# Masked counts in float16, squared once, and degrees as the diagonal of m'm

**Trace summary.** The page is one execution under the profiler, slowest core; times in us unless marked ns, Lnnn a source line. Parts: engine busy times, 40 slices in busy tenths (PEclk is TensorE's granted clock), DMA queues, the critical chain, the costliest instruction groups (busy, mean ns, idle before and its releaser), DMA issues.

```text
span 924.2 us, 13715 instructions
## 1 busy us (share of the span) xinstructions
PE 809.4 (88%) x4710; PEld 421.3 (46%) x4710; DVE 673.7 (73%) x1006; ACT 472.9 (51%) x532; POOL 158.7 (17%) x160
## 2 busy tenths in 40 slices
PE   2876867583359999999999999999999999999998
PEld 0433442243124445555555555555555555555553
DVE  7999979878866677666676767666676767666673
ACT  3878815244413465544555555544555555544550
POOL 3898926534510000000000000000000000000000
PEclk9999869595669999999999999999999999999999
DMA  9988703201102332222222332222222332222112
GB/s 356 406 314 320 289 4 133 92 1 46 45 0 110 141 115 91 93 91 91 91 91 113 121 128 91 91 91 91 91 91 113 118 130 92 91 91 91 46 46 91
DMA packets 29115, 109.48 MB, mean 118 GB/s; under 512 B 3360, under 2 KB 3488, under 8 KB 28064
## 3 DMA queue, kind: packets, MB, share of 16 engines
q1 hardware_dynamic: 29088, 109.13, 31.3%
HBM read 75.56 MB, written 33.55 MB: 118 GB/s over the span
## 4 chain that ended last, share of the span: by engine, by line
PE 69%; ACT 1%; DVE 1%; issue 0%; ACTq 0%
PE psum L1152 61%; PE psum L1143 8%; ACT xring L518 1%; DVE gout L880 0%; ACT region_a L546 0%; DVE s L951 0%; ACT aop L546 0%; ACTq L583 0%
## 5 line engine op out<-in xcount | busy, mean ns | idle before, releaser
L1152 PE MATMUL psum<-tt,aop 128*128 128x512 f16 x1344 | 302.3, 383 | 29.7 <-ACT region_a L546 17.9
L1152 PE MATMUL psum<-tt,region_a 128*128 128x512 f16 x1344 | 297.6, 379 | 0.8 <-DVE gout L880 0.8
L1152 PEld LDWEIGHTS psum<-tt,aop 128*128 128x128 f16 x1344 | 131.4, 99 | 185.7 <-issue 37.2
L1152 PEld LDWEIGHTS psum<-tt,region_a 128*128 128x128 f16 x1344 | 130.1, 98 | 153.3 <-issue 1.7
L889 DVE SCALAR_TENSOR_TENSOR gout<-psum,w_back,gout 128x512 f32<-128x512 f32 x96 | 71.9, 749 | 70.3 <-PE psum L1152 70.3
L880 DVE SCALAR_TENSOR_TENSOR gout<-psum,w_back,xring 128x512 f32<-128x512 f32 x128 | 95.3, 746 | 35.1 <-PE psum L1152 31.2
L587 ACT ACTIVATE s<-psum 128x512 f32<-128x512 f32 x28 | 16.7, 597 | 152.6 <-PE psum L1143 152.6
L897 DVE TENSOR_TENSOR region_a<-region_a 128x1024 f16<-128x1024 f32 x56 | 68.6, 1226 | 32.9 <-ACT region_a L578 32.9
L997 PE MATMUL psum<-tt,ident 128*128 128x512 f32 x128 | 69.9, 699 | 25.0 <-ACT tt L429 25.0
L1143 PEld LDWEIGHTS psum<-w,region_a 128*128 128x128 f16 x1344 | 79.7, 98 | 13.4 <-issue 0.5
L1143 PE MATMUL psum<-w,region_a 128*128 128x128 f16 x1344 | 84.2, 219 | 0.0
(11 more groups left out here) (154 smaller groups left out, 760.2 us busy)
## 6 DMA issues: line engine op xcount, KB each, us to landing
xring<-in_x_dram SPq DMA_DIRECT2D x96, 512.0 KB, 4.6
out_dram<-gout SPq DMA_DIRECT2D x64, 512.0 KB, 2.6
region_a<-in_x_dram SPq DMA_DIRECT2D x32, 512.0 KB, 5.9
gout<-in_L_gnn_gumbel_dram SPq DMA_DIRECT2D x4, 1024.0 KB, 6.2
tt<-in_L_gnn_gumbel_dram SPq DMA_DIRECT2D x2, 1024.0 KB, 8.0
xring<-in_L_gnn_gumbel_dram SPq DMA_DIRECT2D x2, 1024.0 KB, 11.5
gout<-in_adj_dram SPq DMA_DIRECT2D x1, 64.0 KB, 4.1
bias_c<-in_L_gnn_bias_dram SPq DMA_DIRECT2D x1, 0.5 KB, 15.9
```

The source lines that it names most:

```text
L1152: mm = nc.tensor.matmul(bank, a[:, j * P:(j + 1) * P], tt[:, t, part, j, :], start=(opens and j == 0 and a is hi and part == 0), stop=(j = ...
```

**Timings so far.**

| what | before |
|---|---|
| median of 3 runs (lowest to highest) | 925.15 us (924.78 to 925.26) |
| the profiled execution: its time, its span | 925.98 us, 924.2 us |
| PE busy | 809.4 us (88%) |
| PE weight loads busy | 421.3 us (46%) |
| DVE busy | 673.7 us (73%) |
| ACT busy | 472.9 us (51%) |
| POOL busy | 158.7 us (17%) |
| chain that ended last: PE L1152, PE L1143 | 61%, 8% of the span |

**Task.**

```python
# h: layer norm and relu of x (64, 128, 1024); n = 1024 nodes, weight = adj (128 x 128)
adj = (score0 > score1)                        # n x n, 0 or 1
adj_sym = clip(adj + adj.T, 0, 1)
nmask = clip(adj_sym + eye(n), 0, 1)
common = nmask @ nmask.T                       # integer counts, n x n
valid = adj_sym * (common > 1) > 0
struct = where(valid, common / max_common * common, 0)
W = adj * struct
deg = W.sum(axis=0)
dinv = where(deg > 0, deg ** -0.5, 0)
Wn = dinv[:, None] * W * dinv[None, :]
xw = einsum('nbt,to->nbo', xp, weight)
out = x + (einsum('sd,sbt->dbt', Wn, xw) + bias)   # transposed back to x's layout
```

**Patch.** The counts are no longer squared out of PSUM. DVE multiplies them by the adjacency rows as it reads them from PSUM and writes float16 m; on the block with the diagonal a second DVE instruction clears entries that are one. This frees the PSUM buffer, in place of ACT's square. ACT squares m into `a_m` (float32). The two float16 parts and their column sums go; the degrees come from eight 128 x 128 products m'm per block, accumulated over the blocks in PSUM, whose diagonals DVE extracts by a multiplication with the identity and a row sum. The diagonal matrix moves to another buffer, and the loads of x 4 and x 5 wait for `rrow_done` in place of `common_done`. In what follows the declarations and the semaphores are left out.

```diff
@@ sync @@
-            sp.wait_ge(common_done, len(PIECES))
+            sp.wait_ge(rrow_done, 1)
             load_x(4, 4)
             load_x(5, 5)
@@ gpsimd @@
-            for i in range(NB - 1):
-                pool.wait_ge(ahi_made, i + 1)
-                nc.gpsimd.tensor_tensor(a_lo[:, i, :], a_m[:, i, :], a_hi[:, i, :],
-                                        ALU.subtract).then_inc(alo_pool, 1)
@@ scalar @@
-            def high_a(p):
-                i, c0, c1 = PIECES[p]
-                act.wait_ge(a_made, p + 1)
-                nc.scalar.activation(a_hi[:, i, c0:c1], a_m[:, i, c0:c1], ACT.Copy).then_inc(ahi_made, 1)
             for p, (i, c0, c1) in enumerate(PIECES):
-                act.wait_ge(common_done, p + 1)
-                act.wait_ge(c16_made, min(i + 1, NB - 1))
-                nc.scalar.activation(a_m[:, i, c0:c1], big[i % 2][:, c0:c1], ACT.Square,
-                                     scale=C_DOWN).then_inc(sq_common, 1)
-                if p >= NB:
-                    high_a(p - 1)
-                    continue
-                if i >= 1:
-                    high_a(i - 1)
-            high_a(len(PIECES) - 1)
-            act.wait_ge(deg_done, 1)
-            nc.scalar.activation(col_s[:, :], deg_ps, ACT.Sqrt).then_inc(degs_made, 1)
+                act.wait_ge(m_made, p + 1)
+                nc.scalar.activation(a_m[:, i, c0:c1], m16[:, i, c0:c1], ACT.Square).then_inc(a_made, 1)
+            act.wait_ge(deg_made, 2)
+            nc.scalar.activation(col_s[:, :], deg[:, :], ACT.Sqrt).then_inc(degs_made, 1)
@@ vector @@
             for p, (i, c0, c1) in enumerate(PIECES):
                 if i + 1 < NB - 1:
                     keep_common(i + 1)
-                dve.wait_ge(sq_common, p + 1)
-                if c0 <= i * P < c1:
-                    on_diag = a_m[:, i, i * P:(i + 1) * P]
-                    nc.vector.scalar_tensor_tensor(out=on_diag, in0=on_diag, scalar=A_ONE, in1=on_diag,
-                                                   op0=ALU.is_gt, op1=ALU.mult).then_inc(more_than_one, 1)
-                    dve.wait_ge(more_than_one, i + 1)
-                nc.vector.tensor_tensor(a_m[:, i, c0:c1], a_m[:, i, c0:c1], adj_m[:, i, c0:c1],
-                                        ALU.mult).then_inc(a_made, 1)
-            low_a(NB - 1)
-            low_a(NB)
+                dve.wait_ge(common_done, p + 1)
+                with_self = c0 <= i * P < c1
+                nc.vector.tensor_tensor(m16[:, i, c0:c1], big[i % 2][:, c0:c1], adj_m[:, i, c0:c1],
+                                        ALU.mult).then_inc(m_kept if with_self else m_made, 1)
+                if with_self:
+                    m_self = m16[:, i, i * P:(i + 1) * P]
+                    dve.wait_ge(m_kept, i + 1)
+                    nc.vector.scalar_tensor_tensor(out=m_self, in0=m_self, scalar=1.0, in1=m_self,
+                                                   op0=ALU.is_gt, op1=ALU.mult).then_inc(m_made, 1)
+            dve.wait_ge(deg_done, 1)
+            for h in range(2):
+                nc.vector.tensor_tensor(halves(on_diag)[h].rearrange("p (j n) -> p j n", n=P),
+                                        halves(gram_ps)[h].rearrange("p (j n) -> p j n", n=P),
+                                        ident[:, :].rearrange("p (a n) -> p a n", a=1).broadcast_to([P, 4, P]),
+                                        ALU.mult).then_inc(ondiag_made, 1)
+            for h in range(2):
+                dve.wait_ge(ondiag_made, h + 1)
+                nc.vector.tensor_reduce(deg[:, 4 * h:4 * h + 4], halves(on_diag)[h].rearrange("p (j n) -> p j n", n=P),
+                                        AX.X, ALU.add).then_inc(deg_made, 1)
@@ tensor @@
-            def degree(p):
-                i, c0, c1 = PIECES[p]
-                pe.wait_ge(alo_pool if i < NB - 1 else alo_dve, i + 1 if i < NB - 1 else p - (NB - 2))
-                for part in (a_hi, a_lo):
-                    for j in range(c0 // P, c1 // P):
-                        mm = nc.tensor.matmul(deg_ps[:, j:j + 1], part[:, i, j * P:(j + 1) * P], ones16[:, 0:1],
-                                              start=(i == 0 and j == 0 and part is a_hi),
-                                              stop=(i == NB - 1 and part is a_lo), skip_group_check=True)
+            def degree(i):
+                pe.wait_ge(m_made, i + 1 if i < NB - 1 else len(PIECES))
+                for j in range(NB):
+                    m = m16[:, i, j * P:(j + 1) * P]
+                    mm = nc.tensor.matmul(gram_ps[:, j * P:(j + 1) * P], m, m, start=(i == 0 and j * P % HALF == 0),
+                                          stop=(i == NB - 1), skip_group_check=True)
                 return mm
             for i, c0, c1 in PIECES:
                 if i >= 2:
-                    pe.wait_ge(sq_common, i - 1)
+                    pe.wait_ge(m_made, i - 1)
...
                 if i >= 4 and c0 == 0:
                     degree(i - 4)
-            degree(NB - 4)
-            degree(NB - 3)
-            degree(NB - 2)
-            degree(NB - 1)
-            degree(NB).then_inc(deg_done, 1)
+            for i in range(NB - 4, NB):
+                mm = degree(i)
+            mm.then_inc(deg_done, 1)
```

More of the change, by code:

```diff
@@ L53, in bass_preln_graph_layer @@
     B_UP = 2.0 ** 5
-    C_DOWN = 1.0 / 8
-    A_ONE = C_DOWN ** 2
     TINY = 1e-18
@@ L113, in bass_preln_graph_layer @@
             "p (a n) -> p a n", n=N)
-        a_hi = adj_m
-        a_lo = goutf.bitcast(fp16).rearrange("p (a n) -> p a n", n=N)
-        diag_d = gout[:, 2, :]
+        m16 = goutf.bitcast(fp16).rearrange("p (a n) -> p a n", n=N)
+        on_diag = xring[:, 4, :]
+        diag_d = xring[:, 5, :]
         t_spare = xring[:, 6:8, :].rearrange("p a n -> p (a n)").rearrange("p (j n) -> p j n", n=HALF)
@@ L153, in bass_preln_graph_layer @@
         rnorm = sb("rnorm", [P, NB])
+        deg = sb("deg", [P, NB])
         dinv = sb("dinv", [P, NB])
@@ L163, in bass_preln_graph_layer @@
         norm_ps = big[1][:, 0:NB]
-        deg_ps = xwp[0][:, 0:NB]
+        gram_ps = xwp[0]
         r_ps = xwp[1]
@@ L212, in bass_preln_graph_layer @@
         c16_made = sem("c16_made")
-        sq_common = sem("sq_common")
-        more_than_one = sem("more_than_one")
+        m_kept = sem("m_kept")
+        m_made = sem("m_made")
         a_made = sem("a_made")
         deg_done = sem("deg_done")
+        ondiag_made = sem("ondiag_made")
+        deg_made = sem("deg_made")
         degs_made = sem("degs_made")
         dinv_made = sem("dinv_made")
-        ahi_made = sem("ahi_made")
-        alo_pool = sem("alo_pool")
-        alo_dve = sem("alo_dve")
         diagd_made = sem("diagd_made")
@@ L789, in _ @@
                 nc.vector.tensor_scalar(nm_m[:, i, :], sym_ps[i], 1.0, None, ALU.min).then_inc(nm_odd, 1)
-            def low_a(p):
-                i, c0, c1 = PIECES[p]
-                dve.wait_ge(ahi_made, p + 1)
-                nc.vector.tensor_tensor(a_lo[:, i, c0:c1], a_m[:, i, c0:c1], a_hi[:, i, c0:c1],
-                                        ALU.subtract).then_inc(alo_dve, 1)
             def keep_common(i):
@@ L823, in _ @@
             dve.wait_ge(degs_made, 1)
+            dve.wait_ge(deg_made, 2)
             link(nc.vector.tensor_scalar(col_y[:, :], col_s[:, :], TINY, None, ALU.max))
             link(nc.vector.reciprocal(dinv[:, :], col_y[:, :]))
-            refine(deg_ps, dinv[:, :])
-            nc.vector.scalar_tensor_tensor(out=dinv[:, :], in0=deg_ps, scalar=0.0, in1=dinv[:, :],
+            refine(deg[:, :], dinv[:, :])
+            nc.vector.scalar_tensor_tensor(out=dinv[:, :], in0=deg[:, :], scalar=0.0, in1=dinv[:, :],
```

**After the run.** Run time stayed within half a per cent, up by 0.42%.

The changed kernel takes 928.56 us (median of 8 runs, 926.92 to 931.15) against 925.03 us for the kernel before (8 runs, 923.88 to 925.97). The ratio is 1.0042, 95% interval 1.0026 to 1.0057: 0.4% slower, 3.5 us by the medians. The runs of the changed kernel spread over 4.2 us, those of before over 2.1 us. One run of the kernel before, beside the experiments, took 1027.25 us with its granted clock at 0.82 in the mean and is left out of the ratios.

A forecast was written before the change was run, and what follows sets the result against it. DVE set the graph stage's pace before; the change adds a serial PE-copy-mask loop. Root 1.4 us later at full clock, half speed adding about 4 and 2 us; likeliest +4.5, between the cases: 929.6 us, range 925.5 to 933.5.

The forecast's parts named there:

- clock step: Graph stage: half speed from about block 4 on adds about 4 us to count products, 2 to final m'm.
- The serial loop: Graph stage from block 2 on: PE, copy, mask, PE in turn; PE begins block 2 at 196.0, against 193.12 before.
- The undisturbed masks: DVE masking in the graph stage, with POOL's split gone: about 1.25 us for a masked block out of PSUM.
- The diagonal block's instruction: DVE's extra instruction on the diagonal block in the graph stage: some 0.3 us.
- The walk at full clock: Graph stage at 2.4 GHz: last m'm near 221.6, root at about 224.5 against 223.08, 1.4 us later.
- the diagonal: Taking the diagonal before the root: four DVE instructions of 512 columns, 0.7 us each, 2.8 us together.
- the other outcome: Clock holds, diagonal instructions and handovers shorter: loop ends 3 us earlier, about 923.5 us; chance of faster by over 0.2% 0.10.

**Why the prediction was right in direction and size, and where its clock step failed.**

**Main cause.** The change frees a PSUM buffer by DVE's mask (the multiplication by the adjacency rows) in place of ScalarE's square, and DVE's program copies block i+1, which PE must first finish, ahead of masking block i, while block i+2 needs the buffer of block i. So PE and DVE take turns: PE waits 2.51 us ahead of block 2, DVE then waits 4.66 us. Moving the copy behind the mask, with every instruction kept, took the kernel from 928.56 to 912.1 us. The loop, with the falls of the clock that it brings, costs 16.5 us, and the rest of the change gains 12.9 us on the kernel before (925.02 us in that comparison); the 3.5 us measured are their difference. The late release alone, put into the kernel before, cost 8.7 us (933.75 us), although its masks of 1024 columns became quicker by it, 1.23 us in the mean in place of 2.00.

**The serial loop** was foreseen, block by block: PE, copy, mask, PE. The prediction put block 2 at 196.0 with block 1's products over at 193.3, a gap of 2.7 us; it was 2.51 us. One reading on the way was off: in the kernel before, the copy of block 1 did not run when PE began block 2 at 193.12; it began at 193.32. That PE did not wait for it holds all the same.

**The undisturbed masks** were foreseen at about 1.25 us for a block read from PSUM, and took 1.21 us; in the kernel before the same work took 2.00 us in the mean, up to 3.04 us beside POOL. The diagonal block's instruction was put at 0.3 us and took 0.29 us. The Trainium skill, "SBUF — State Buffer", section "Who interferes with whom", says that a DVE instruction with two SBUF inputs contends with a GpSimd instruction that reads SBUF. The trace agrees: the masks of 3.03 us, with both inputs in SBUF, came while POOL was splitting, and one that ran before POOL's first instruction took 1.23 us. With only the release moved in the kernel before, the same float32 masks of 1024 columns no longer met a split and took 1.23 us in the mean.

**The walk at full clock** gave 1.4 us later than before for the root of the degrees. With PE's gaps filled by products that nobody reads, so that the granted clock stayed at 1.00, the stage took 32.91 us from DVE's first copy of a block to the root against 32.84 us before: no later. The term was 1.3 us too large; the diagonal, put at 2.8 us, took 2.5 us, and the way from the start of a copy to PE's next block took 2.47 us at block 2, where the walk had 2.71.

**The clock** was the step that failed in its form in the execution traced. The prediction had it fall once, at about block 4, and stay at half speed to the end of the stage, for about 4 us in the count products and 2 us in the m'm products at the end. It fell in block 2 and came back before the block's end, and did so again in block 3 and, coming back just behind it, in block 4, and did not fall again before the root: blocks 2, 3 and 4 took 4.45, 4.02 and 3.05 us against 2.76, 2.34 and 1.89 us, 4.5 us more, and from 215 to 230 us it was at 1.00, so the last m'm products cost nothing extra. Filling the gaps gave 3.8 us back (924.77 us), within the 0 to 6 us that the prediction allowed. The form that it expected does occur elsewhere: in the kernel before the clock fell at about 210 us and stayed at 0.50 beyond the root, and with the degrees taken as column sums it rose after two falls and then stayed at 0.50 from about 213.6 us to the root. Which form the untraced runs of the changed kernel took is not known.

**The size.** 929.6 us was forecast, 4.5 us over; 928.56 us came, 3.5 us over. "Slower by over 0.2%" held. That the sum came so near is partly luck: its walk was 1.3 us too long, and the clock's part in it, 3.1 us of the 4.5, was 0.7 us less than what filling the gaps gave back. Behind the root the delay was carried on as said: the profiled stage is 4.8 us longer from copy to root.

**What it did not see** is how near the other outcome was. It named the loop and gave its walk, but did not put a price on it by walking the same instructions in the other order. It had the undisturbed masks and the loop about even, but for 1.4 us; the rest of the change was worth 12.9 us net once the loop was open, and the order of the copy and the mask on DVE decided the sign.

**What to carry to other kernels.**

When a buffer's release moves to another engine, look at what stands ahead of the releasing instruction in that engine's program: if that waits for the engine that wants the buffer, two buffers serve as one. Its sign in a profile is two engines that idle in turn, each released by the other: here PE idled up to 2.5 us ahead of a block while DVE was busy only about 2 of 5 us. Before judging such a change, walk its instructions in the other order too: 928.56 us and 912.1 us differ by one copy and one mask changing places.

**What the runs showed of the hardware.**

TensorE's clock can fall and rise again within a block of a few microseconds. Once PE had been idle for 2.51 us it was at 1.00 still, and it fell to 0.50 (1.2 GHz) inside the block 2 that followed, and was back at 1.00 (2.4 GHz) before that block ended. Stretches of one microsecond of the changed kernel (busy time of PE, PEld, DVE, ACT, POOL, then the granted clock, DMA share and GB/s):

```profile
196.00:197.00 1.00, 0.00 (x0) 0.00 (x0) 0.92 (x2) 0.01 (x1) 0.00 (x0) 1.00 0.00 0
197.00:198.00 1.00, 0.99 (x5) 0.51 (x5) 0.00 (x0) 1.00 (x1) 0.00 (x0) 0.66 0.00 0
198.00:199.00 1.00, 1.00 (x5) 0.60 (x4) 0.00 (x0) 0.05 (x1) 0.00 (x0) 0.50 0.00 0
...
200.00:201.00 1.00, 1.00 (x6) 0.49 (x5) 0.00 (x0) 0.00 (x0) 0.00 (x0) 0.63 0.00 0
201.00:202.00 1.00, 0.58 (x5) 0.27 (x3) 0.38 (x1) 0.00 (x0) 0.00 (x0) 1.00 0.00 0
```

So such a gap can be paid for twice, once as waiting and once in the work behind it, and the second part varies. The same gap of 2.51 us was followed by a block 2 of 4.45 us here and of 2.77 us with the degrees taken as column sums, where the clock first fell in block 3; PE's work is the same in both kernels up to there. The Trainium skill, "TensorE: Matmul & The Clock Gate", Part 1, says that the number of products that run slow before the clock rises differs from run to run of one kernel. Each kernel here has one trace, so no run here shows it for one kernel.

The spread of the times does not follow the gaps. With open gaps the runs spread over 4.2 us (8 runs), 3.8 us (10 runs, column sums) and 1.4 us (4 runs, the late release in the kernel before); with the gaps filled over 2.0 us (10 runs), with the mask first over 3.2 us (4 runs), and in the kernel before over 3.8 us (18 runs).

A VectorE multiplication of 128x1024 float32 with both inputs in SBUF took 1.23 us alone and 3.03 us when it began while GpSimd's subtraction of the same size ran; the one on 128x128 went from 0.28 us to 2.20 us at most.
